# Attention: one over the sum of weights as exp(-ln(sum)) on ScalarE instead of reciprocals on VectorE

## The edit

The copy of the sums from PSUM becomes a natural logarithm, and after the copy of the result ScalarE takes the exponential of its negative, which is one over the sum. The reciprocals on VectorE and the function that made them go away. The exponential waits for the logarithm and signals GpSimd.

```diff
@@ scalar, sums_copy(u, j)
                 act.wait_ge(y_stored[j], u.at(16, 1))
-                nc.scalar.copy(den[:, j], den_bank).then_inc(den_copied, 1)
+                nc.scalar.activation(den[:, j], den_bank, ACT.Ln).then_inc(den_copied, 1)
                 nc.scalar.copy(acc[:, j], pv_bank).then_inc(acc_copied, 1)
+                act.wait_ge(den_copied, u.at(2, j + 1))
+                nc.scalar.activation(den[:, j], den[:, j], ACT.Exp, scale=-1.0).then_inc(inv_ready, 1)
@@ vector
-            def invert(u, j, quarter):
-                if quarter == 0:
-                    dve.wait_ge(den_copied, u.at(2, j + 1))
-                q = slice(quarter * P, (quarter + 1) * P)
-                ins = nc.vector.reciprocal(den[:, j, q], den[:, j, q])
-                if quarter == 3:
-                    ins.then_inc(inv_ready, 1)
@@ vector, body(u)
                 for t in range(NS):
-                    if not exists(u.plus(1)):
-                        if t == 5:
-                            for quarter in range(4):
-                                invert(u, 0, quarter)
-                    else:
+                    if exists(u.plus(1)):
                         for slot in range(len(SLOTS) - 1):
                             for c in slot_pieces(t, slot):
                                 piece_max(u.plus(1), c)
-                            if t in (5, 6) and slot in (1, 3):
-                                invert(u, 0, (t - 5) * 2 + slot // 2)
@@
                 if exists(u.plus(1)):
                     row_max(u.plus(1))
-                for quarter in range(4):
-                    invert(u, 1, quarter)
                 if exists(u.plus(3)):
                     rope(u.plus(3), True)
```

## The program it belongs to

```python
x = x + 0.5 * ffn(layernorm(x))          # 8 experts, the best 2 of each token
x = x + attention(layernorm(x))
x = x + 0.5 * ffn(layernorm(x))
# attention: x is (8, 1024, 512), 16 heads of 32
q, k, v = split_heads(x @ w_q.T), split_heads(x @ w_k.T), split_heads(x @ w_v.T)
q, k = rope(q), rope(k)
scores = einsum('bhqd,bhkd->bhqk', q, k) * 32 ** -0.5
probs = softmax(where(causal, -inf, scores), axis=-1)
y = einsum('bhqk,bhkd->bhqd', probs, v)
return merge_heads(y) @ w_o.T
```

## Where the time went without the edit

| what | value |
|---|---|
| time, median of 3 | 3573.95 us |
| profiled execution, its own time | 3578.91 us |
| its span | 3576.9 us |
| TensorE matmul busy | 3102.8 us (87%) |
| VectorE busy | 2191.0 us (61%) |
| ScalarE busy | 1435.5 us (40%) |
| GpSimd busy | 1137.8 us (32%) |
| L1516 reciprocal, 256 times | 228.9 us, mean 926 ns |
| L1397 copy of the sums, 64 times | 38.6 us, mean 604 ns |
| L1390 Exp, 1536 times | 675.2 us, mean 500 ns |
| stretch of attention, 700 to 2760 us: PE / DVE / ACT busy | 1930.6 / 1277.2 / 892.0 us of 2060 us |
| granted TensorE clock in it | 0.96 |

### Profiler output for the unedited kernel

The page is one execution under the profiler, slowest core; times in us unless marked ns, Lnnn a source line. Parts: engine busy times, 40 slices in busy tenths (PEclk is TensorE's granted clock), DMA queues, the critical chain, the costliest instruction groups (busy, mean ns, idle before and its releaser), DMA issues. The chain is left out here.

```text
span 3576.9 us, 54303 instructions
## 1 busy us (share of the span) xinstructions
PE 3102.8 (87%) x18906; PEld 2097.5 (59%) x18906; DVE 2191.0 (61%) x5507; ACT 1435.5 (40%) x3160; POOL 1137.8 (32%) x1174
## 2 busy tenths in 40 slices
PE   4639999689999999999999999999986777749998
PEld 3428888455555555655555555555543655638887
DVE  6776666476656666567476576576452444376665
ACT  5523333134435344354354444445343333313333
POOL 4325554223223223222222223223222232125554
PEclk7769999889999999999999999999998878869999
DMA  8723331444443533534435335344342544223331
GB/s 280 267 33 100 106 103 60 159 131 123 117 125 95 150 93 90 159 87 121 127 91 142 106 95 137 106 113 118 89 101 83 177 155 141 92 29 103 104 108 42
DMA packets 195910, 416.75 MB, mean 117 GB/s; under 512 B 39718, under 2 KB 48934, under 8 KB 195648
## 3 DMA queue, kind: packets, MB, share of 16 engines
q1 hardware_dynamic: 164992, 345.31, 33.0%
q0 software_dynamic: 29120, 67.45, 6.0%
q10 hardware_dynamic: 1536, 0.53, 0.1%
HBM read 267.27 MB, written 173.80 MB: 123 GB/s over the span
## 5 line engine op out<-in xcount | busy, mean ns | idle before, releaser
L1390 ACT ACTIVATE att_probs<-banks 128x512 f32<-128x512 f32 (+3 forms) x1536 | 675.2, 500 | 717.3 <-PE banks L1645 713.2
L1497 DVE CUSTOM_DVE_ANT_0 banks<-banks,att_hide_k 128x128 f32<-128x128 f32 (+3 forms) x1024 | 491.7, 502 | 447.8 <-PE banks L1615 445.3
L1615 PE MATMUL banks<-att_ks,att_qs 96*128 96x512 f32 (+3 forms) x1536 | 569.0, 405 | 49.4 <-DVE att_mxp L1497 34.7
L1645 PE MATMUL banks<-att_qs,att_ks 97*128 97x512 f32 (+3 forms) x1536 | 535.1, 378 | 52.5 <-DMA att_qs<-att_mrow 24.6
L1320 POOL TENSOR_SCALAR_AFFINE_SELECT att_probs<-att_probs 128x512 f32<-128x512 f32 x256 | 162.4, 634 | 1142.5 <-ACT att_probs L1390 1142.5
L1615 PEld LDWEIGHTS banks<-att_ks,att_qs 96*128 96x128 f32 x1536 | 287.2, 192 | 405.6 <-DVE att_mxp L1497 204.3
L1500 DVE TENSOR_REDUCE att_mxp<-banks 128x1 f32<-128x512 f32 x512 | 349.9, 683 | 92.0 <-PE banks L1615 91.6
L1645 PEld LDWEIGHTS banks<-att_qs,att_ks 97*128 97x128 f32 x1536 | 289.9, 194 | 164.9 <-ACT att_probs L1390 78.0
L1666 PE MATMUL banks<-att_probs,att_v 128*32 128x512 f32 (+3 forms) x3072 | 347.4, 525 | 0.0
L1666 PE MATMUL banks<-att_probs,att_ones 128*32 128x512 f32 (+3 forms) x3072 | 331.6, 504 | 0.0
L933 DVE SCALAR_TENSOR_TENSOR ffn_expert_hs<-banks,ffn_xg,ffn_expert_hc 128x128 f32<-128x128 f32 x364 | 111.4, 347 | 230.4 <-ACT ffn_expert_hc L894 230.3
(11 more groups left out here) (217 smaller groups left out, 5611.1 us busy)
## 6 DMA issues: line engine op xcount, KB each, us to landing
att_qs<-rope_tmp SPq DMA_DIRECT2D x96, 512.0 KB, 6.9
att_ks<-rope_tmp SPq DMA_DIRECT2D x96, 512.0 KB, 13.4
ffn_route_x<-x SPq DMA_DIRECT2D x32, 1024.0 KB, 6.8
x_rows<-ffn_route_x SPq DMA_DIRECT2D x32, 1024.0 KB, 5.8
att_wqk<-weight_parts SPq DMA_DIRECT2D x32, 1024.0 KB, 5.8
rope_tmp<-att_roped_hi SPq DMA_DIRECT2D x64, 512.0 KB, 3.0
rope_tmp<-att_ra SPq DMA_DIRECT2D x64, 512.0 KB, 3.0
att_xt<-x SPq DMA_DIRECT2D x16, 1024.0 KB, 9.0
```

The costliest lines, as they stand in the source:

```text
L1390: nc.scalar.activation(probs[:, t % 2, h, first:QB], s_bank[n % RING][:, first:QB], ACT.Exp, scale=SCALE).then_inc(exp_done, 1)
L1497: nc.vector.tensor_tensor_reduce(out=bank, in0=bank, in1=hide_k[:, QB - (k1 - k0):], scale=1.0, scalar=-BIG, op0=ALU.add, op1=ALU.max, acc ...
L1615: nc.tensor.matmul(w_bank[c % RING][:, 0:k1 - k0], qs[0:3 * HD, u.g % 2, h, i * P:(i + 1) * P], ks[0:3 * HD, u.g % 2, h, k0:k1], start=Tru ...
L1645: nc.tensor.matmul(s_bank[n % RING][:, first:QB], ks[0:3 * HD + 1, u.g % 2, h, kt * P:(kt + 1) * P], qs[0:3 * HD + 1, u.g % 2, h, qb * QB ...
```

## Forecast, written ahead of the run

The prediction took TensorE, busy 87% of the span, to bound the attention stage. Middle 3.0 plus end 1.1 minus relief 0.3 gave 3.8 us a unit, 122 us over 32 units: 3,690 us, range 3,576 to 3,720 us.

## Timing with the edit

New time over old: 1.0378, so slower.

The kernel with the change takes 3710.68 us, the median of 4 runs (3707.19 to 3716.6), against 3575.3 us of the kernel before on the same chip. The ratio is 1.0378, 95% interval 1.0363 to 1.0393: 3.8% or about 135 us slower. The prediction was 3,690 us.

The account below looks back on a forecast made before the run.

Parts of the forecast that it names:

- Loads or none: ScalarE in attention: each change between Exp and Ln was taken to need a table load of 1.28 us, as Sqrt does.
- Middle of the unit: ScalarE's three exponentials before TensorE's weighting: no slack, so two loads and one activation (3.2 us) delay them, counted as 3.0 us.
- End of the unit: Copy of sums to copy of maxima: 3.2 us use up 2.03 us idle and delay the row's transfer by about 1.1 us.
- Relief of VectorE: Reciprocals leaving VectorE: a piece of the maxima waits some 0.3 us behind one, so 0.3 us a unit is gained.
- The sum: Attention, per unit: 3.0 + 1.1 - 0.3 = 3.8 us, times 32 units is 122 us slower.
- The rival without loads: ScalarE in attention: one table serves Exp and Ln, nothing is loaded; 10 us in all, 3,584 us; chance 40%.

## Review

### Why the prediction was right in its outcome and wrong in its terms

The main cause of the measured 3.8% is the 128 table loads of ScalarE, 1283 ns each, that the alternation of Exp and Ln brought, and of them the 64 in the middle of the units. With the same arithmetic and one table loaded for both functions the kernel took 3566.81 us against 3710.68 us, ratio 0.9972 against 1.0378. With the logarithm of the middle left out, so that the 64 loads at the ends of the units stayed and the 64 in the middle went, it took 3565.09 us. With as many loads as in the change, but the middle's logarithm and exponential moved behind the next four exponentials, it took 3642.15 us.

- Loads or none: the prediction took the two functions to be loaded as Sqrt and Exp are, and gave 40% to one shared table. The trace with the change has 64 + 64 loads. This step decided the outcome, and it was right. The page "ScalarE: Activation LUTs" of the Trainium skill (the section on table sets) has a set with exp and ln; loaded by name it serves both here, with no load between them, so on that point this case agrees. The page "ScalarE activation tables: per-element evaluation and per-set limits" of the Trainium skill (section "Table sets in the compiler and the runtime") says that loads are placed per block, for the longest run; in this program they alternated, 64 loads for Ln and 64 for Exp, although the shared set carried the run from one square root to the next once it was loaded by name. Here the measurement decides.
- Middle of the unit: the prediction said that nothing there is slack and put 3.0 us. It read the wrong wait: the weighting comes behind the step's fourth score, which needs the first exponential, not the last. That had about 0.8 us of slack, as the score started at 1408.12 and the first exponential was over near 1407.3 (an estimate). That the weighting started just as the last one ended was chance: with one table for both functions it started at 1401.24, 0.9 us before the four exponentials of its time (1400.01 + 2.12) were over. With one table the extra exponential moved nothing in the unit looked at (2.70 us from the logarithm to the weighting, as from the copy before). With the loads the stretches ahead of the weighting grew by 1.38 + 1.26 = 2.6 us in the mean. And behind the stall of about 2.5 us the granted clock was 0.51 for the next 3.5 us: the weighting took 3.17 instead of 1.86 us in the mean. The prediction had no term for that 1.3 us. These 4.0 us are net of what VectorE's relief gave back. Against the kernel that has neither reciprocals nor the two functions (62.14 us a unit in the mean, 66.79 with the change) the middle cost 4.65 us, half more than said.
- End of the unit: the prediction said that the loads use up the 2.03 us of idle time and delay the transfer by 1.1 us. It cost nothing: the first load runs ahead of the wait for TensorE, in idle time, so only 1.28 + 0.63 us had to fit. The copy of the row of maxima stood 3.10 us behind the logarithm, 3.11 us behind the copy before, and the kernel with loads at the ends alone (3565.09 us) was no slower than the one without any (3566.81 us). This is the step that failed outright.
- Relief of VectorE: put at 0.3 us in each unit, for the wait of a piece behind a reciprocal. That wait of 0.28 us stayed when only the reciprocals were taken away. The kernel took 3554.83 us then, 24 us less than before, 0.74 us a unit (0.64 us in the mean of the units, 62.78 to 62.14), and mostly not in ordinary units: where VectorE also prepares the next batch a wait of TensorE fell from 1.58 to 0.22 us. The clock that was not granted fell by 20 us as well, and how much of the 24 us is due to it stays open. The term was less than half of what was measured, and in the wrong place.
- The sum, 3.8 us a unit, stood beside 4.0 us measured because its errors cancelled: the middle was 1.6 us too low, the end 1.1 us too high and the relief 0.3 us too small. The nearness of 3,690 us is luck in that. Its own sum, 3,574 + 122 us, is 3,696 us; the point was set 6 us below it.
- The rival without loads was put at 3,584 us, slower than before. Measured it is faster, 3566.81 us: against 3554.83 us with neither reciprocals nor the two functions, these cost 12 us in all, about 0.4 us a unit and not 0.6, and VectorE's relief was 24 us and not 10.

### What to carry to other kernels

Before a function of ScalarE is put between others, look in the trace for table loads and for which functions they stand; a trade that is good in itself (here 0.3% faster) was 3.8% slower with the loads, and naming a set that has both functions removed them. Where a detour has to be made, its price is that of its place: 64 loads in idle time cost nothing, 64 ahead of work that a three-bank ring was waiting for cost about 145 us. To a stall of TensorE add what the clock does behind it: at the weighting alone it was 1.3 of the 4.0 us a unit. Over the whole execution the clock that was not granted grew by 62 us, while the span grew by 129 us.

### What the runs showed of the hardware

- A table load does not wait for what its activation waits for: at the end of the unit it ran at 1414.59, and the logarithm at 1417.41, when TensorE was done.
- A change of function took 1.30 us from the end of the copy (1446.61 + 0.58) to the start of the exponential (1448.49), nearly all of it the load of 1.28 us. The page "ScalarE: Activation LUTs" of the Trainium skill (section "What ACT_TABLE_LOAD costs") adds a drain of about 1380 ns to each switch; no such time shows here, and the measurement decides.
- After TensorE had been busy 3.35 of 6.10 us, the clock granted for the next 3.5 us was 0.51; this is the 1.2 GHz level. With the middle's logarithm and exponential moved behind the next four exponentials, TensorE waited 0.62 us in an ordinary unit (busy 5.64 of 6.30 us) and the clock stayed at 1.00; in a unit with the square root it waited 3.65 us, and the clock was 0.50 over the 5 us around the end of that wait.
